# A graph network's first pass: reading the places of a block's digit counts into registers together

### Which function is being tuned?

```python
h = relu(layernorm(x))
# two mean-aggregating layers
h = relu(segment_sum(h[src] @ W1.T + b1, dst) / max(cnt, 1))
x = x + segment_sum(h[src] @ W2.T + b2, dst) / max(cnt, 1)
# a layer with edge types
h = relu(layernorm(x))
m = relu(concat(h[src], edge_emb_W[edge_type]) @ msg_W.T + msg_b)
agg = segment_sum(m, dst) / clip(deg, 1)
t = h + agg @ upd_W.T + upd_b
x = x + layernorm(t) * ln_g + ln_b
```

### What does the change do?

`add_count` no longer reads its place. `count_bases(b)` reads all places of block `b` one after the other, each into a register of its own, and is called in unit 5, directly behind the issue of the next unit's one-hots, ahead of `group_hot`, `group_add` and the sort step of that unit. The reads are 50 as before, and waits and adds are the same.

```diff
+            def count_bases(b):
+
+                return [dve.value_load(base_high[0:1, groups[0]:groups[0] + 1], min_val=0, max_val=N // DIGIT) for groups in COUNTS[b]]
+
-            def add_count(b, k):
+            def add_count(b, k, at):
 
                 if COUNTS_BEFORE[b] + k > 0:
                     dve.wait_ge(counted, COUNTS_BEFORE[b] + k)
                 dve.wait_ge(digits_done, b)
-                g = COUNTS[b][k][0]
-                at = dve.value_load(base_high[0:1, g:g + 1], min_val=0, max_val=N // DIGIT)
                 V.tensor_tensor(count2[:, bass.ds(at, HIGHS)], count2[:, bass.ds(at, HIGHS)], digits_ps[k], ALU.add).then_inc(counted, 1)
...
                             if counts > 0:
-                                add_count(b, 0)
+                                add_count(b, 0, bases[0])
...
                             if counts > 3:
-                                add_count(b, 3)
+                                add_count(b, 3, bases[3])
...
                         if layer == 0 and at + 1 < NB[0] * U:
                             make_hots(at + 1)
+                            if u == 5:
+                                bases[:] = count_bases(b)
...
-                owns = []
+                owns, bases = [], []
```

More of the change, by code:

```diff
@@ L2528, in sort_step @@
                             if counts > 1:
-                                add_count(b, 1)
+                                add_count(b, 1, bases[1])
                             if b + 2 < SORTED:
@@ L2532, in sort_step @@
                             if counts > 2:
-                                add_count(b, 2)
+                                add_count(b, 2, bases[2])
                         elif u == 6:
```

### Where does the old version spend its time?

One profiled execution on the slowest core, in us unless ns is written; L12 is line 12 of the kernel. 1 busy time (PEld: TensorE's weight loads), 2 busy tenths in 40 slices (PEclk: granted clock), 3 DMA queues, 4 the chain that ended last, 5 costly groups with the idle time before them and its releaser, 6 DMA issues.

```text
span 1537.3 us, 35034 instructions
## 1 busy us (share of the span) xinstructions
PE 1311.4 (85%) x13033; PEld 1205.0 (78%) x13033; DVE 1149.7 (75%) x2404; ACT 1198.5 (78%) x1397; POOL 1079.7 (70%) x1015
## 2 busy tenths in 40 slices
PE   0489889888988988789899899689999999999992
PEld 0388878787887888577777777589999999999992
DVE  7899989898999987524344434577788888877875
ACT  6589988888898997768688788567777877877773
POOL 4767767788777772677777777277777777777771
PEclk9999999999999999899999999899999999999997
DMA  7244444444444334675556556688878887877771
GB/s 181 86 144 141 163 147 135 137 157 146 141 153 151 123 103 130 179 201 142 170 144 184 167 173 172 203 219 236 231 228 230 248 243 220 240 231 217 239 211 56
DMA packets 191400, 269.87 MB, mean 176 GB/s; under 512 B 29416, under 2 KB 149896, under 8 KB 191224
## 3 DMA queue, kind: packets, MB, share of 16 engines
q1 hardware_dynamic: 163576, 210.86, 44.0%
q0 software_dynamic: 27648, 56.68, 14.3%
HBM read 190.99 MB, written 76.44 MB: 174 GB/s over the span
## 4 chain that ended last, share of the span: by engine, by line
PE 26%; DVE 21%; POOL 19%; issue 16%; ACT 8%; DMA 6%; DVEq 3%; SPq 0%; ACTq 0%; POOLq 0%
PE banks L1397 26%; POOL rows_all L1011 18%; DVE region_b L1876 3%; DMA rows_all<-table,src_all 3%; DVE dst_hot L1876 3%; ACT near L1296 2%; ACT near_wide L1329 2%; DMA dst_slots<-dst_tab 2%; DVE src_hot L1876 2%; DVE hot L1876 1%; DVE region_b L1910 1%; DVEq L2398 1%; DVE src_in_all L1876 1%; ACT region_b L1107 1%; DVEq L1955 1%
## 5 line engine op out<-in xcount | busy, mean ns | idle before, releaser
L1011 POOL DMA_INDIRECT rows_all<-table,src_all x864 | 1026.5, 1188 | 354.0 <-issue 271.5
L1329 ACT ACTIVATE near_wide<-near_in 128x1024 fp32r<-128x1024 uint8 (+1 forms) x288 | 238.1, 886 | 69.9 <-PE banks L1397 61.9
L1296 ACT ACTIVATE near<-banks 128x1024 fp32r<-128x1024 f32 (+2 forms) x288 | 235.6, 854 | 69.8 <-PE banks L1397 67.6
L1397 PE MATMUL banks<-near,htab 128*128 128x256 f32 x1764 | 278.4, 297 | 0.0
L1397 PE MATMUL banks<-near_wide,htab 128*128 128x512 f32 x882 | 230.7, 411 | 14.5 <-ACT near_wide L1329 14.5
L1361 ACT ACTIVATE dst_wide<-dst_slots 128x1792 fp32r<-128x1792 bf16 (+1 forms) x120 | 190.4, 1586 | 65.8 <-DMA dst_slots<-dst_tab 45.8
L1397 PEld LDWEIGHTS banks<-near,htab 128*128 128x128 f32 x1764 | 230.4, 193 | 3.4
L1301 ACT ACTIVATE near_bytes<-near 128x1792 uint8<-128x1792 f32 (+1 forms) x144 | 229.2, 1591 | 4.6
L1397 PE MATMUL banks<-hot,rows_all 128*128 128x128 f32 x1728 | 215.4, 279 | 14.8 <-DMA rows_all<-table,src_all 14.8
L1397 PEld LDWEIGHTS banks<-hot,rows_all 128*128 128x128 f32 x1728 | 207.4, 195 | 19.2 <-issue 17.6
L1397 PEld LDWEIGHTS banks<-near_wide,htab 128*128 128x128 f32 x882 | 162.8, 194 | 60.7 <-ACT near_wide L1329 25.1
(11 more groups left out here) (236 smaller groups left out, 1957.5 us busy)
## 6 DMA issues: line engine op xcount, KB each, us to landing
near_in<-near_tab SPq DMA_DIRECT2D x108, 192.0 KB, 2.6
near_tab<-near_bytes SPq DMA_DIRECT2D x72, 224.0 KB
rows_all<-table,src_all POOLq DMA_INDIRECT x864
near_tab<-near_bytes SPq DMA_DIRECT2D x72, 192.0 KB
src_in_all<-src_tab SPq DMA_DIRECT2D x60, 224.0 KB
region_b<-type_tab SPq DMA_DIRECT2D x60, 224.0 KB
dst_slots<-dst_tab SPq DMA_DIRECT2D x30, 448.0 KB
src_in_all<-src_tab SPq DMA_DIRECT2D x60, 192.0 KB
```

Source lines behind the costliest of these rows:

```text
L1011: nc.gpsimd.indirect_dma_start(out=to[:, c, :], out_offset=None, in_=tab[layer], in_offset=bass.IndirectOffsetOnAxis(ap=cols[:, c:c + 1], ...
L1296: nc.scalar.activation(near[slot][:, at:at + own, :], near_ps[h][:, 0:own, :], ACT.Copy)\
L1329: nc.scalar.activation(wide_piece(n, h), near_slot(n)[:, :, at:at + size, :].rearrange("p b j f -> p j b f"), ACT.Copy).then_inc(near_wide ...
L1397: return nc.tensor.matmul(to, left, right, start=start, stop=stop)
```

### What were the times without the change?

| what | value |
|---|---|
| time, median of 3 runs | 1538.27 us (1536.66 to 1545.77) |
| the profiled execution: own time / span | 1539.62 / 1537.3 us |
| granted TensorE clock, mean | 0.974 of full speed |
| busy over the span: PE, DVE, ACT, POOL | 1311.4, 1149.7, 1198.5, 1079.7 us |
| busy from 100 to 590 us: PE, DVE, ACT, POOL | 430.3, 452.2, 435.5, 365.3 us |
| chain that ended last, whole span | PE 26%, DVE 21%, POOL 19%, issue 16%, ACT 8%, DMA 6%, DVEq 3% |
| of the chain from 100 to 590 us | PE banks L1397 23.0%, issue 17.7%, ACT near L1296 7.6%, DVE dst_hot L1876 6.9%, DVEq L1955 2.7% |

### Did it help?

Change in run time: -0.38%.

| | before | after |
|---|---|---|
| median of 20 runs each | 1537.95 us | 1532.38 us |
| ratio after to before | | 0.9962, interval 0.9948 to 0.9977 |
| profiled execution: own time / span | 1539.62 / 1537.3 us | 1533.28 / 1531.3 us |
| granted TensorE clock | 0.974 | 0.971 |
| last add of digit counts starts at | 585.9 us | 579.6 us |

The change makes the kernel about 6 us faster (by the interval 3.5 to 8.0 us). The last two rows place it: the last add of counts, which stands near the end of the first pass, is 6.3 us earlier, and what follows it takes as long as before. That the two figures agree to 0.1 us is partly chance: in the six other profiled executions of this document what follows the last add takes 952.5 to 958.7 us. So timed medians carry the noise of the later passes, and the place of a mark in the first pass is the steadier measure.

The account below looks back on a forecast made before the run. VectorE was taken to lead the first pass by little (busy 452 of 490 us, TensorE 430). Of 13.5 us idle, 2 to 3 us come back; a little under half of about 11 us, 4.5 us, arrives: 1533.8 us, between 1526.5 and 1540.

Parts of the forecast that it names:

- The gross prize: First pass, VectorE's adds of digit counts: 12.5 us idle at reads plus 1.0 us behind one another, 13.5 us at most.
- The remainder behind the one-hots: First pass, ten blocks of four reads: some 0.5 us bare in each, giving back 2 to 3 us, at most 5.
- How much reaches the end: First pass to kernel end: a little under half of 11 us less VectorE idle time arrives, 4.5 us.
- The sum: Whole kernel: 4.5 us gained in the first pass, later passes untouched, 1533.8 us expected.
- The other side: First pass: uncovered reads delay adds and sort steps TensorE waits for, removed gaps were slack; about 3 us later, 1541 us.

### Why was the prediction right, and which two of its steps missed?

The main cause of the measured gain of about 6 us: in the first pass VectorE no longer stands still in front of the adds of digit counts while its sequencer reads their places. That idle time fell from 13.5 to 0.9 us because the reads now run while long one-hot instructions, or a wait for TensorE, keep the engine occupied or idle anyway. Cover was shown to be the cause by moving the same four reads, still together, directly to the adds: without cover the kernel took 1543.16 us, 0.26% more than the kernel before, and the adds had 17.7 us of idle time. The change took 12.6 us of idle time away at the adds and put 6.5 us back elsewhere; the last add of counts came 6.3 us earlier, an instruction of ScalarE near the end of the pass 5.9 us, and the kernel was 5.6 us shorter (1537.95 to 1532.38 us). The later passes took the same 953.7 us in both profiled executions, as the prediction had said.

Point by point:

- **The gross prize.** The prediction counted 13.5 us of idle time in front of the adds and took nearly all of it as removable. 12.6 us went. Right.
- **The remainder behind the one-hots: missed.** The prediction said that the reads, moved behind the one-hots of the next unit, leave 2 to 3 us bare, at most 5. It was 6.9 us in front of the three instructions that can come next, against 0.4 us before. It had priced a read at 0.52 us, without the steps between its parts; reads begin every 0.62 us in the trace, so four last 2.5 us, not 2.1. It took 0.5 us bare in each full block; measured were 0 (reads that began with 3.8 us of work still queued) to 1.28 us, which is more than the 0.80 us that the adds of that block had lost before. And it left out that where a group's sum is added next, its own read of a window's place follows the four: in one block VectorE then stood still for 1.85 us ahead of the group's sum. Of these only some 0.45 us were a loss, since before the change it had waited 1.40 us for TensorE at the same place. In all, VectorE's idle time in the pass fell by 6.2 us (38.1 to 31.9) and not by 11.
- **How much reaches the end: missed.** The prediction took a little under half, from the shares of the chain of waits in the first pass. It was nearly all: 6.2 us less idle time of VectorE moved ScalarE's instruction near the end of the pass by 5.9 us and the kernel by 5.6. When every read was done twice in the new place, 27.0 us more idle time at the reads (in front of the adds and of the three instructions that can follow the reads) moved that instruction by 21.7 us and the kernel from 0.9962 to 1.0083 of the time before, 18.6 us. The chain's shares say who holds the chain for how long, not what happens to the others when VectorE goes sooner. In the kernel before, TensorE's weight loads waited 46.4 us for VectorE's one-hots and ScalarE 48.2 us for TensorE in this pass; that the gain passes by these waits is argued from them and not tested alone. The share isn't fixed, either: below the time of the change it falls to about a half (4.0 of 6.7 us without reads, 3.2 of 6.9 us with the reads spread).
- **The sum.** 4.5 us were forecast and 5.6 measured (1533.8 us forecast, 1532.38 measured). That the time came out so near is partly luck, as two errors cancelled: the idle time saved was taken nearly twice too large, and the share that arrives less than half of what it was.
- **The other side.** The feared case, the reads bare ahead of what TensorE waits for, was real as a mechanism (6.9 us) but smaller than the 12.6 us taken away, and those had not been slack. With all reads doubled it wins: 1551.0 us.

What stays open: what the bare reads of the change still cost. Without any reads the kernel took 0.9946 and 0.9925 of the time before in two comparisons, the change 0.9962 and 0.9970; the last add came 4.5 and 4.6 us earlier in the two pairs of traces. So some 4 us are likely left, but the times alone bound them only loosely. Spreading the reads, one behind the one-hots of each of four units, took away nearly all the bare time (0.9 us of "issue" left at these instructions) and put the last add at 576.0 us, but the kernel's time, ratio 0.9954 (0.9936 to 0.9972), can't be told from the change. As the idle time at the reads goes, the waits for TensorE's sums and for the stores of the one-hots grow, from 9.7 to 14.3 us: there VectorE gives back part of what it no longer loses to reads (its idle time is 29.1 us, 2.8 less than with the change, though 6.9 us of "issue" went).

### What carries over to other kernels?

- A register read behind a short instruction costs the engine nearly its whole length (0.58 us of idle time behind a cast of 0.21 us); behind queued work that lasts longer than the read it costs nothing (0.9 us of idle time over 50 reads that stood one by one behind two one-hots). Cover is what counts: count the reads against the work queued ahead of them, with the full distance from read to read and with reads that follow of their own accord.
- Four covered singly are better hidden than four in a burst. Look where idle time turns up after such a move, in front of other instructions, and sum the idle time of the engine over the stretch before saying what was saved.
- VectorE was busy 92% of this pass and fed the others, and nearly all of the idle time that the change took from it passed to the end (5.9 of 6.2 us); the share of the chain was a poor measure of it. Judge this by a mark on another engine: one on the engine itself moves with its idle time by arithmetic alone. And expect less from the next step: of what went below the change about a half arrived.

### What did the runs show of the hardware?

- A read of one place into a register on VectorE's sequencer took 0.62 us from one to the next, in every burst looked at: 0.30 to 0.31 us of load, 0.18 to 0.19 us of register operation, 0.02 us of assertion, and three steps of 0.03 to 0.04 us. The loads alone show 297 to 309 ns in the minimum and median in all kernels that read; single ones took up to 1.03 us. The Trainium skill, "DMA: Bandwidth & Descriptors", section "Latency and other measured facts", gives a floor of about 600 ns for `tensor_load`: the trace agrees if the whole read is meant (0.62 us), not for the load instruction alone (0.30 us).
- Nothing behind a read started until it was done: in the changed kernel a one-hot that needs none of the registers started 0.05 us after the fourth read's last step had ended at 173.44 us, the engine having been idle for 1.28 us; in the kernel before the same one-hot started at 172.18 us with no idle time ahead of it. What had been issued ahead went on: at 201.30 us of the changed kernel the first read began as `from_hot_end` started (201.32), with `src_in_all` still queued behind it. The Trainium skill, "Advanced Engine Details and Errata", section "Sequencer and Instruction Queues", says that other engine instructions can be read and queued while a control instruction executes; for these register reads on VectorE the measurement says otherwise, and it decides.
